# Float32r projections in three passes, and softmax maxima turned by VectorE and moved through memory

**Profiler page.** How to read it: one execution, slowest core, us unless ns; L and a number is a source line. 1 busy time by engine, 2 the same in 40 slices (tenths; PEclk the granted TensorE clock), 3 DMA queues, 4 the chain that set the end, 5 groups by cost and what they waited for, 6 DMA issues and landing times. The chain is left out here.

```text
span 1410.8 us, 32095 instructions
## 1 busy us (share of the span) xinstructions
PE 1282.6 (91%) x9654; PEld 922.3 (65%) x9655; DVE 861.0 (61%) x2348; ACT 787.8 (56%) x1625; POOL 401.9 (28%) x560
## 2 busy tenths in 40 slices
PE   3789999999999999999998988879999999999990
PEld 1334555555555555555555457879999999999990
DVE  1567787878788887878788566224434444443444
ACT  0055666676666666666766672435455555545544
POOL 3012223232323333332323234122223222222223
PEclk7599999999999999999999999989999999999995
DMA  4234332323232323233232311656666666666656
GB/s 142 81 105 143 115 92 89 96 74 111 70 115 68 104 79 94 88 93 93 87 91 66 125 53 64 206 150 192 209 195 189 206 200 186 200 205 190 192 143 246
DMA packets 102385, 185.15 MB, mean 131 GB/s; under 512 B 30769, under 2 KB 69937, under 8 KB 92049
## 3 DMA queue, kind: packets, MB, share of 16 engines
q1 hardware_dynamic: 88512, 164.85, 35.9%
q0 software_dynamic: 13776, 19.09, 6.4%
HBM read 125.68 MB, written 31.93 MB: 112 GB/s over the span
## 5 line engine op out<-in xcount | busy, mean ns | idle before, releaser
L1007 ACT ACTIVATE b_arena<-p_pe 128x1024 f32<-128x1024 f32 x256 | 262.0, 1023 | 202.5 <-PE p_pe L828 198.7
L1221 DVE TENSOR_REDUCE b_nmx<-p_pm 128x2 f32<-128x1024 f32 x256 | 311.8, 1218 | 75.5 <-PE p_pm L823 74.0
L823 PE MATMUL p_pm<-b_halves 32*128 32x512 f32 x1024 | 194.8, 456 | 31.9 <-DVE b_nmx L1221 19.2
L658 POOL DMA_INDIRECT sums<-b_vx,b_kept x71 | 122.1, 1720 | 337.8 <-DMA sums<-b_vx,b_kept 303.3
L828 PE MATMUL p_pe<-b_halves 32*128 32x512 f32 x1024 | 189.6, 446 | 4.0 <-ACT b_arena L1007 4.0
L823 PEld LDWEIGHTS p_pm<-b_halves 32*128 32x128 f32 x1024 | 80.4, 190 | 130.8 <-DVE b_nmx L1221 79.4
L894 PE MATMUL p_pv<-b_w_high,b_hidden_high 128*128 x568 | 165.5, 291 | 0.0
L896 PE MATMUL p_pv<-b_w_high,b_hidden_low 128*128 x568 | 161.2, 284 | 0.0
L895 PE MATMUL p_pv<-b_w_low,b_hidden_high 128*128 x568 | 160.2, 282 | 0.0
L1034 ACT ACTIVATE b_vx<-p_pe,b_b 128x128 f32<-128x128 f32 x280 | 79.8, 368 | 117.1 <-PE p_pe L878 117.1
L878 PE MATMUL p_pe<-b_x2t,b_arenaf 128*128 128x128 f32 x1120 | 133.1, 278 | 11.0 <-DVE b_x2t L1274 8.8
(11 more groups left out here) (166 smaller groups left out, 2202.0 us busy)
## 6 DMA issues: line engine op xcount, KB each, us to landing
b_arenaf<-in_w SPq DMA_DIRECT2D x71, 1024.0 KB, 5.0
b_halves<-b_arena SPq DMA_DIRECT2D x128, 128.0 KB
b_xg<-sorted_x SPq DMA_DIRECT2D x71, 129.0 KB, 4.0
b_halves<-b_arena SPq DMA_DIRECT2D x32, 256.0 KB
b_phi<-in_phi SPq DMA_DIRECT2D x32, 256.0 KB, 2.9
b_arena<-in_w SPq DMA_DIRECT2D x8, 1024.0 KB, 5.2
values<-b_xg SPq DMA_DIRECT2D x32, 136.0 KB, 1.7
b_arena<-values SPq DMA_DIRECT2D x128, 34.0 KB, 2.1
```

What stands on the lines that cost most here:

```text
L658: pool.indirect_dma_start(sums, bass.IndirectOffsetOnAxis(ap=kept[:, t.r, 1:2].bitcast(U32), axis=0), yo[:, t.r % 2, :], None, bounds_chec ...
L823: done = nc.tensor.matmul(pm[:, i, :], q[peak.r][r, j * P:j * P + P], k[peak.r][r, :], start=first, stop=last)
L1007: act.activation(prob[:, c0:c0 + 2 * S], pe_[:, :, :].rearrange("p a s -> p (a s)"), ACT.Exp, scale=0.25).then_inc(s_exp, 1)
L1221: dve.tensor_reduce(nmx[:, peak.r % 2, c0:c0 + NJ + 1:NJ], pm[:, :, :], AX.X, ALU.max, negate=True).then_inc(s_red, 1)
```

**Old kernel.**

| | before |
|---|---|
| time, median of 3 (us) | 1404.71 (1404.05 to 1409.34) |
| the profiled execution's own time (us) | 1412.6 |
| its span (us) | 1410.8 |
| mean granted TensorE clock | 0.959 |
| PE busy (us, share) | 1282.6 (91%) |
| DVE busy | 861.0 (61%) |
| ACT busy | 787.8 (56%) |
| POOL busy | 401.9 (28%) |
| `L1007` exponential on ACT, 128x1024, each | 1.02 us |
| records of `L828` between 300 and 700 us, 32 for one unit | 530 |

**Task.**

```python
Q = x @ wq + bq; K = x @ wk + bk; V = x @ wv + bv        # heads of 16, reshaped to (B*16, 512, 16)
scores = einsum('bqd,bkd->bqk', Q, K) / sqrt(16)
ctx = einsum('bqk,bkd->bqd', softmax(scores), V)
out = ctx @ wo + bo; out = layernorm(out + x) * gamma + beta
x = layernorm(x + out)
x = layernorm(x + cross_attention(x, ctx_1024, phi))
x = layernorm(x + mixture_of_experts(x))                 # top 2 of 8, hidden 1024, gelu
```

**Modification.** Three things. (1) The Q, K, V projections, two float32 matmuls for each result, become six float32r matmuls: input and weights are each split into a rounded high part and a remainder, and high*high, high*low and low*high are summed. The weights are split once at the start, the input once for each unit (a copy on ScalarE, a subtraction on GpSimd, at step 9 of the iteration before). (2) The maxima are no longer turned into rows by four TensorE transposes and a ScalarE copy out of PSUM; VectorE transposes them in blocks of 32 in SBUF at step 4, and they go to a tensor in memory and back into the operand's rows. (3) The end of routing (seven small VectorE instructions that make slots) moves from step 1 to step 3, where it stands behind the addition of the bias to V; GpSimd's scatter of it moves from step 5 to step 7. The split parts take the place of expert 4's second weights, which are loaded later; the splitting of the experts' weights is placed anew for that.

```diff
+        maxima = nc.dram_tensor("maxima", (4, 2 * HEADS * NJ, P), F32).ap()
+        mx_turned = mrow[:, 0:2 * HEADS * NJ]
...
-        SPLITS = [(e, c) for e in (4, 5, 6, 0, 7, 1, 2, 3) for c in range(2)]
-        HIGHS = [(UNITS - 3, 9), (UNITS - 3, 13), (UNITS - 2, 9), (UNITS - 2, 13), (UNITS - 1, 3), (UNITS - 1, 4),
+        SPLITS = [(e, c) for e in (5, 4, 6, 0, 7, 1, 2, 3) for c in range(2)]
+        HIGHS = [(UNITS - 2, 3), (UNITS - 2, 5), (UNITS - 2, 9), (UNITS - 2, 13), (UNITS - 1, 3), (UNITS - 1, 4),
...
-        LOWS = [(UNITS - 2, 6)] * 2 + [(UNITS - 1, 6)] * 4 + [(UNITS, 6)] * 5 + [(UNITS + 1, 6)] * 4 + [(UNITS + 2, 6)]
+        LOWS = [(UNITS - 1, 6)] * 6 + [(UNITS, 6)] * 5 + [(UNITS + 1, 6)] * 4 + [(UNITS + 2, 6)]
...
 # sync, behind the store of the values
+                    sp.wait_ge(s_mt, at(u.n + 1))
+                    sp.dma_start(maxima[u.r].rearrange("c (g r) -> g c r", r=HT), mx_turned).then_inc(s_md, 16)
...
-                    sp.wait_ge(s_mrow, at(u.n + 1))
-                    sp.dma_start(q_high[u.r][1:P:D, :].bitcast(F32), mrow[0:2 * HEADS, :]).then_inc(s_mr[u.r], 16)
+                    sp.wait_ge(s_md, at(16 * u.n + 16))
+                    sp.dma_start(q_high[u.r][1:P:D, :].bitcast(F32).rearrange("h (j t) -> h j t", j=NJ),
+                                 maxima[u.r].rearrange("(j h) t -> h j t", j=NJ)).then_inc(s_mr[u.r], 16)
...
 # gpsimd
+                    if k == 9 and front.plus(1).real() and front.off >= 0:
+                        split_x(front.plus(1))
-                    late = placed(k, 5, route)
+                    late = placed(k, 7, route)
...
+                pool.tensor_tensor(xt_low, xt[:, u.r], xt_high.bitcast(F32), ALU.subtract).then_inc(s_xtl, 1)
...
 # tensor
+            def project(bank, columns):
+                for e in range(ET):
+                    nc.tensor.matmul(bank, xt_high[:, e, :], wqkv_high[:, e, columns], start=e == 0, stop=False)
+                    nc.tensor.matmul(bank, xt_high[:, e, :], wqkv_low[:, e, columns], start=False, stop=False)
+                    last = nc.tensor.matmul(bank, xt_low[:, e, :], wqkv_high[:, e, columns], start=False, stop=e == ET - 1)
...
                 if k == 0 and front.real():
-                    pe.wait_ge(s_xt[front.r], at(32 * front.b + 32))
+                    pe.wait_ge(s_xtl, at(front.n + 1))
                     bank(0, s_q32, 2 * front.n + 1)
-                    for e in range(ET):
-                        last = nc.tensor.matmul(pz[:, 0, :], xt[:, front.r, e, :], wqkv[:, e, 0:2 * E], start=e == 0, stop=e == ET - 1)
-                    last.then_inc(s_pqk, 1)
+                    project(pz[:, 0, :], slice(0, 2 * E)).then_inc(s_pqk, 1)
...
-                if k == 7 and row.real():
-                    for j in range(NJ):
-                        last = nc.tensor.transpose(mrow_t[0:2 * HEADS, j * P:j * P + P], mx[:, 2 * HEADS * j:2 * HEADS * j + 2 * HEADS], identf[:])
-                    last.then_inc(s_mt, 1)
...
 # scalar
+            act.activation(wqkv_high, wqkv[:], ACT.Copy).then_inc(s_wqh, 1)
+            split_x(Unit(0, 0))
-                    act.activation(mrow[0:2 * HEADS, :], mrow_t[0:2 * HEADS, :], ACT.Copy).then_inc(s_mrow, 1)
...
 # vector
+            dve.tensor_tensor(wqkv_low, wqkv[:], wqkv_high.bitcast(F32), ALU.subtract).then_inc(s_wql, 1)
+                if k == 4 and row.real():
+                    dve.wait_ge(s_xm, at(2 * row.n + 2))
+                    dve.transpose(mx_turned, mx[:]).then_inc(s_mt, 1)
-                late = placed(k, 1, route)
+                late = placed(k, 3, route)
```

More of the change, by code:

```diff
@@ L156, in build_decoder @@
         wqkv = square(carve(ET * 3 * E, arena1))
+        wqkv_low, wqkv_high = (square(rounded(f"wqkv_{part}", ET * 3 * E, "arena1", word)[:, :])
+                               for part, word in (("low", 0), ("high", 4 * FC * E)))
+        xt_high, xt_low = (square(rounded(f"xt_{part}", ET * P, "arena1", 4 * FC * E + ET * 3 * E + word)[:, :])
+                           for part, word in (("high", 0), ("low", ET * P)))
         bqkv = carve(3 * E, arena1)
@@ L255, in build_decoder @@
         oq = pv[:, 1, :]
-        mrow_t = pv[:, 1, :]
         scores8 = pv[:, 1, 0:NE]
@@ L267, in build_decoder @@
         s_xp = [sem(f"x_phi_loaded{g}") for g in range(4)]
+        s_wqh = sem("first_weights_high")
+        s_wql = sem("first_weights_low")
+        s_xth = sem("xt_high")
+        s_xtl = sem("xt_low")
         s_pqk = sem("proj_qk_done")
@@ L281, in build_decoder @@
         s_mt = sem("max_transposed")
-        s_mrow = sem("max_row_written")
+        s_md = sem("max_rows_stored")
         s_mr = [sem(f"max_rows_moved{g}") for g in range(4)]
@@ L471, in iteration @@
                     sp.dma_start(values[f.r], xv.rearrange("p g w -> p (g w)")).then_inc(s_vd, 16)
+                u = st_["row"]
+                if u.real():
+                    sp.wait_ge(s_mt, at(u.n + 1))
+                    if not u.among_first(4):
+                        sp.wait_ge(s_mr[u.r], at(16 * u.b))
+                    sp.dma_start(maxima[u.r].rearrange("c (g r) -> g c r", r=HT), mx_turned).then_inc(s_md, 16)
+                if f.real():
                     if not (f.among_first(4)):
@@ L499, in with_weights @@
                 soft = st_["soft"]
-                if 0 <= soft.off < 4:
-                    load_w2(4 + soft.off)
+                if 0 <= soft.off < 3:
+                    load_w2(5 + soft.off)
                 if soft.off == UNITS - 3:
@@ L506, in with_weights @@
                         sp.wait_ge(s_hd[g], 96 * UNITS // 4)
-                    load_w2(0, 1, 2)
+                    load_w2(4, 0, 1, 2)
                 if soft.off == UNITS:
@@ L634, in iteration, with split_x @@
                                                     pl[:, g, c, :], None, bounds_check=NE * REGION + P - 1).then_inc(s_sc[g], 16)
+            def split_x(u):
+                pool.wait_ge(s_xth, at(u.n + 1))
+                pool.nop(nofuse=True)
+                pool.tensor_tensor(xt_low, xt[:, u.r], xt_high.bitcast(F32), ALU.subtract).then_inc(s_xtl, 1)
             pool.wait_ge(s_pad, 1)
@@ L678, in bank @@
                 read[z] = (reader, count)
+            def project(bank, columns):
[3 more added lines that the diff above has]
+                    last = nc.tensor.matmul(bank, xt_low[:, e, :], wqkv_high[:, e, columns], start=False, stop=e == ET - 1)
+                return last
             def turn_over(times):
@@ L692, in side @@
                 if k == 0 and front.real():
-                    pe.wait_ge(s_xt[front.r], at(32 * front.b + 32))
+                    if front.first():
+                        pe.wait_ge(s_wql, 1)
+                    pe.wait_ge(s_xtl, at(front.n + 1))
                     bank(0, s_q32, 2 * front.n + 1)
-                    for e in range(ET):
-                        last = nc.tensor.matmul(pz[:, 0, :], xt[:, front.r, e, :], wqkv[:, e, 0:2 * E], start=e == 0, stop=e == ET - 1)
-                    last.then_inc(s_pqk, 1)
+                    project(pz[:, 0, :], slice(0, 2 * E)).then_inc(s_pqk, 1)
                 if k == 2 and front.real():
                     bank(1, s_q32, 2 * front.n + 2)
-                    for e in range(ET):
-                        last = nc.tensor.matmul(pz[:, 1, 0:E], xt[:, front.r, e, :], wqkv[:, e, 2 * E:3 * E], start=e == 0, stop=e == ET - 1)
-                    last.then_inc(s_pvv, 1)
+                    project(pz[:, 1, 0:E], slice(2 * E, 3 * E)).then_inc(s_pvv, 1)
                 if k == 2 and cross.real():
@@ L710, in side @@
                     pe.wait_ge(s_ot, at(attn.n + 1))
-                    if row.real():
-                        pe.wait_ge(s_mrow, at(row.n))
                     if route.real() and not route.first():
@@ L792, in router @@
                     pe.wait_ge(s_x2te, at(route.n + 1))
-                    if row.real():
-                        pe.wait_ge(s_mrow, at(row.n + 1))
-                    elif attn.real():
+                    if attn.real():
                         pe.wait_ge(s_c, at(attn.n + 1))
@@ L903, in _, with split_x @@
         def _(act):
+            def split_x(u):
+                act.wait_ge(s_xt[u.r], at(32 * u.b + 32))
+                if not u.first():
+                    act.wait_ge(s_pvv, at(u.n))
+                act.activation(xt_high, xt[:, u.r], ACT.Copy).then_inc(s_xth, 1)
             act.wait_ge(s_k, NCONST)
+            act.wait_ge(s_wf, 32)
+            act.activation(wqkv_high, wqkv[:], ACT.Copy).then_inc(s_wqh, 1)
+            split_x(Unit(0, 0))
             def side(k, st_):
@@ L1058, in _ @@
             dve.wait_ge(s_wf, 32)
+            dve.wait_ge(s_wqh, 1)
+            dve.tensor_tensor(wqkv_low, wqkv[:], wqkv_high.bitcast(F32), ALU.subtract).then_inc(s_wql, 1)
+            dve.wait_ge(s_xth, 1)
+            dve.tensor_tensor(xt_low, xt[:, 0], xt_high.bitcast(F32), ALU.subtract).then_inc(s_xtl, 1)
             def groups(t):
```

(5 more changed lines are left out.)

**Predicted.** TensorE was taken to set the first phase's pace: of 1.6 us saved an iteration 1.4 are kept, 45 us over 32 units, against about 3 and perhaps 1 us for splitting weights. Predicted 1364 us, range 1344 to 1388.

**Outcome.** Faster: a run takes 1.6% less time than it did.

The kernel after takes 1383.48 us (median of 4, 1381.05 to 1386.5) against 1406.68 us (median of 4, 1404.05 to 1409.34): ratio 0.9836, 95% interval 0.9806 to 0.9866, 23 us less. The profiled executions have spans of 1379.3 and 1410.8 us; the profiled one of the kernel before took 1412.6 us, above its other times, so the pair of traces shows 31.5 us where the medians show 23.

What follows compares the result with a forecast made beforehand.

Steps and rivals of the forecast that it cites:

- What bounds it: First phase: TensorE, at 9 tenths, sets the pace, so what leaves its queue shortens the 24.2 us iteration if VectorE's reductions keep up.
- The transposes of the maxima: TensorE's queue in each iteration: the four transposes, 0.60 us, go, which saves 0.55 us.
- The projections: Q, K, V projections on TensorE: six float32r passes replace float32 matmuls of 1.98 and 1.13 us, saving about 0.35 and 0.2.
- The routing: VectorE: the 0.9 us late routing goes behind the reduction and V's bias; 0.5 of TensorE's 0.84 us stall goes.
- GpSimd was called idle enough: Input split in each iteration: GpSimd, at 2 to 3 tenths, takes the subtraction.
- Start and end: Splitting weights before the first projection costs about 3 us net; splitting experts' weights in fewer iterations perhaps 1 us.
- The slower ending: Maxima's second hop through memory lands after the next first scores want it: 2 us wait each, 1428 us; slower 0.06.
- The sum: Savings per iteration add to 1.6 us, of which 1.4 are kept; over 32 units 45 us.

**Why the prediction was right in its direction and too large in its size.**

The main cause of the measured gain is the end of routing, 0.8 us of small VectorE instructions, that moved out from between two of the reductions that release TensorE's next scores. Moved alone, in the kernel before, it gave 1390.6 for 1409.3 us (ratio 0.9875); put back alone, in the kernel after, it took nearly all away (0.9963, against 0.9836 with it). In the traces it is 0.76 and 0.77 us of an iteration that went from 24.17 to 23.18 us.

- **What bounds it.** The prediction took TensorE as the pace, since its slices were at 9 tenths, so that what leaves its queue would shorten the iteration. That is the step that failed. The float32r projections and the missing transposes together, with the routing left in its place, took 0.83 us an iteration of work from TensorE (23.09 to 22.26), and the iteration became only 0.22 us shorter; the other 0.61 us turned into idle time (1.08 to 1.69). Each of the eight gaps between reductions is a chain through both engines; a saving counts where TensorE ends last, and is waiting time elsewhere. In the kernel after, TensorE was just as busy (96.0% for 95.5%), and waited 0.60 us an iteration for reductions, a wait that was 0.5 us in 400 before.
- **The transposes of the maxima, 0.55 us expected.** They stood behind the cross scores, for which VectorE waited, and while VectorE then did its own 1.4 us they were hidden: the gap took 3.92 us with them and 3.90 without. With them put back the iteration took 0.27 us more, but in the next gap and mostly through a collision, told below. With the collision out of the way in both, the iteration was 23.09 us with them and 22.98 without: they are worth 0.11 us. The times were 1379.8 and 1382.3 us, the same within the intervals (ratios 0.9820 and 0.9824).
- **The projections, 0.35 us for Q and K and 0.2 for V.** Q and K gave 0.34 us (first gap 2.63 with float32 and 2.29 with float32r, the routing moved in both). V gave nothing: the second gap is 2.88 and 2.90 us, as VectorE adds its bias behind a reduction that ends at 394.2 us in one iteration after, while the projection is done at 393.8.
- **The routing, 0.5 us expected, 0.76 measured.** It was priced by TensorE's stall of 0.84 us before one transpose, with 0.5 of it to go. Moved alone, it took 0.76 us of that stall (0.08 were left) and 0.77 us of the gap on VectorE: two views of one wait. The wait was rightly seen, and this term was too small.
- **The collision, not foreseen.** GpSimd was called idle enough for the split's subtraction. The subtraction holds a VectorE instruction that begins during it. Where the transposes are kept this costs 0.36 us an iteration (the gap is 3.15 us, and 2.79 with the subtraction moved); in the kernel after it costs 0.21 us (2.90, and 2.69 with it moved), of which the missing transposes give back 0.10. That is why the projections alone came to nothing (ratio 0.9999): 0.35 us gained, 0.36 lost.
- **Start and end.** The first reduction begins 1.3 us later (29.08 for 27.78) where about 3 were expected. From the last reduction to the experts' table it takes 94.4 us after, 95.9 before, in one trace each, so the loss of 1 us in the weights' splitting doesn't show.
- **The slower ending**, a maxima's trip through memory that lands too late, didn't occur: from 300 to 700 us TensorE stood idle for 0.0 us before the scores that need the maxima.
- **The sum.** 0.34 + 0.76 - 0.11 = 0.99 us an iteration in place of 1.4. It was also counted 32 times, and the pipeline isn't full that often: the end of routing first runs in the seventh iteration. The 26 us that the traces show between the start of the sixth iteration's reductions and the last one (647.3 for 621.3 us), less 1.3 at the start, make about 25, near the 23 of the medians, against 41 forecast. The other part of the 31.5 us between the two spans is 4.9 us in the first five iterations, taken at mean granted clocks of 0.79 and 0.83, and 1.9 us behind the last reduction. Neither is a sure effect of the change. With the routing moved alone the first five took 3.9 us less than before, at a clock of 0.85, though that edit changes nothing in them; and what stands behind the last reduction took between 619.8 and 626.5 us in the eight traces, in no order with the edits. The time, 1383.5 us, lies in the range of 1344 to 1388, near its upper end: the range was wide enough to hold terms that gave nothing.

**What to carry to other kernels.**

Where one engine releases another many times in an iteration, list the starts of the releasing instruction and price an edit gap by gap, and count only the iterations in which it runs; a busy share of 9 tenths doesn't say that the engine sets the pace, for here 0.8 us of TensorE's work an iteration could go with 0.2 us gained. Small instructions in front of the releasing one cost their full length, and behind the next engine's operand they may cost nothing. Before an idle engine is given work, look at which instructions of its neighbour run at that moment.

**What the runs showed of the hardware.**

- A VectorE instruction that begins while GpSimd subtracts one SBUF tile from another (0.73 us, 128x256) can be held to its end: a conversion of 128x2 from 0.17 to 0.66 us, a 128x1 subtraction from 0.14 to 0.39. Not all are held: the search for the top two experts' numbers ran within the subtraction in the kernel after and took the 0.16 us that it took elsewhere. The Trainium skill's page "SBUF — State Buffer", section "SBUF: two separate sides", says that GpSimd and a VectorE instruction that has two SBUF inputs or runs in a two-port mode contend for a shared pair of ports, an exclusive lock held for a whole instruction, for which the loser waits entirely. By that rule, the trace agrees: the held 128x1 subtraction has both inputs in SBUF, and the held conversion ended 0.03 us after GpSimd's subtraction, whatever its own length.
- A float32r pass over 512 columns starts 0.23 us after the one before (391.61 and 391.84 in one iteration after), as the prediction scaled it from 256 columns, and six of them shortened the way to the bias on Q and K by 0.34 us against two float32 matmuls.
